# A macaron layer on eight cores: smaller query copies ahead of the first keys, value products between projections, zero matmuls in head 0's step

## The chip, the cores and the metric

One Trainium2 chip, eight cores, one launch. Each core computes its own query rows; no core waits for another. The time is that of the slowest core, in device microseconds. The time before is 175.36 us, the median of three runs (175.19 to 175.86).

## What is computed

A macaron layer over x of 2 x 1024 x 128: half a channel-mixing feed-forward step, attention with 16 heads of 64 and rotary positions under a causal mask, and half a feed-forward step again, each on a layer norm of its input:

```python
x = x + 0.5 * ffn(layernorm(x))      # sigmoid(xr @ W_r.T) * (relu(xk @ W_k.T)**2 @ W_v.T), mixes x with the row before
x = x + attention(layernorm(x))      # softmax(rope(q) @ rope(k).T / 8, causal) @ v @ wo.T + bo, 16 heads
x = x + 0.5 * ffn(layernorm(x))
```

## The kernel before

Four cores share a batch element. Each takes 8 pieces of 33 query rows (264 columns) and all 1024 keys. Every product that feeds the softmax is made of a rounded head and a rest, so that it keeps its precision: `QS`/`KS` hold heads and rests for the first scores (`first_scores`, L934, masks L945), `QB`/`KB` the crossed parts and the shift by the row maximum for the second scores (`second_scores`, L958).

The program is written out engine by engine; semaphores order it, and every engine executes its list in order.

- **Projections.** The 16 heads are four groups of four. A group has three units: its queries, and its keys in two halves. A unit has two fills on TensorE (`project`, L920), each read by two VectorE products with the rotary tables (`products`, L696, into `rt`). GpSimd adds them (`rotate`, L442), ScalarE rounds the sum (`round_unit`, L544), GpSimd makes the rest (L446). Unit (0, 2) takes a quick way over TensorE and VectorE. The two groups of the start are `FIRST_UNITS`; the units of later groups lie in the steps of heads 1 to 3 and 5 to 7.
- **Stacking.** SyncE issues all copies. For a group of four heads it stores the queries to a scratch in HBM (L328), waits, and loads them as `QS` rows twice (L337, L338) and `QB` (L339). Then, head by head, come four copies to `KS` (L358) and two to `KB` (L361). `KS` is a ring of five slots. Behind head 3 stand the stores and the load of the residual (L371 to L375), and only then the queries of heads 4 to 7 and head 4's keys.
- **Value products.** `wvo` holds the value and output weights. GpSimd takes the first column from all of them (L452 to L458), TensorE multiplies four heads at a time (`value_products`, L892), ScalarE copies the result to `VO` (L574). The four groups use banks 3 and 4 in turn, which head 1's first scores need.
- **A head.** First scores in three parts, maxima on ScalarE and VectorE (`begin_max`, `maximum`, L720), transposes (L974), reduction (L725), a row transpose (L980), the shift into `QB` (L735), second scores, exponentials (L561), weighing (`weigh_tokens`, L996), copy (L568), output products (`project_out`, L1013), sum (L750). In TensorE's list the step of head h holds h's second scores, head h-1's weighing, the last part of head h+1's first scores, the first two parts of head h+2's, head h+1's transposes and head h-2's output products.
- **Zero matmuls.** `keep_busy` (L830) multiplies zeros of 512 columns into a free bank, at places of the start and the end.

Of the kernel before, what the change touches and what calls it, by code (L numbers as in the profile page):

```python
# [14 lines left out]
ALU = mybir.AluOpType  # L15
# [59 lines left out]
FIRST_UNITS = [(g, u) for g in range(2) for u in range(UNITS)]  # L75
FIRST_FILLS = 2 * len(FIRST_UNITS)
QUICK_UNIT = (0, 2)

# [16 lines left out]
def score_no(h, part):  # L95
    return 3 * h + part
# [11 lines left out]
def macaron(nc, x_in, halo_in, w_in, b_in, wv_in, wo_in, bv_in, bo_in, rope_k_in, rope_q_in, wr_t, wk_t, wv_t, mu_in,  # L108
            mask_in, tiles_in, first_in, out):
    ctx = ExitStack()  # L110
    with ctx:
# [3 lines left out]
        def sem(name):  # L115
            return ctx.enter_context(nc.semaphore(name))
# [114 lines left out]
        q_stored = sem("q_stored")  # L231
        q_loaded = [sem(f"q_loaded{a}") for a in range(2)]
        k_loaded = [sem(f"k_loaded{a}") for a in range(K_RING)]
        kb_loaded = [sem(f"kb_loaded{a}") for a in range(K_RING)]
# [64 lines left out]
        def _(sp):  # L299
# [23 lines left out]
            def stack_queries(g):  # L323

                sp.wait_ge(part_rests_ready, 2 * pool_units(g, UNIT_Q))
                for h in range(QUAD):
                    rows = slice(HALF * h, HALF * (h + 1))
                    sp.dma_start(q_dram[g, h].rearrange("a p n -> p a n"),  # L328
                                 parts_q[rows, :, :]).then_inc(q_stored, 16)
                sp.wait_ge(q_stored, 16 * QUAD * (g + 1))  # L330
                if g >= 2:

                    sp.wait_ge(shifted, score_no(QUAD * (g - 1), 0))
                slots = slice(QUAD * (g % 2), QUAD * (g % 2 + 1))
                heads = q_dram[g, :, 0:2].rearrange("h a p n -> (a p) h n")
                rests = q_dram[g, :, 2:4].rearrange("h a p n -> (a p) h n")
                sp.dma_start(QS[0:DK, slots, :].bitcast(F32), heads).then_inc(q_loaded[g % 2], 16)  # L337
                sp.dma_start(QS[DK:P, slots, :].bitcast(F32), heads).then_inc(q_loaded[g % 2], 16)  # L338
                sp.dma_start(QB[0:DK, slots, :].bitcast(F32), rests).then_inc(q_loaded[g % 2], 16)  # L339

            def stack_keys(h):
# [8 lines left out]
                for a in range(4):  # L350
# [5 lines left out]
                    elif h % QUAD == 0 and a == 2:  # L356
                        sp.wait_ge(part_rests_ready, 2 * pool_units(g, UNITS - 1))
                    sp.dma_start(KS[HALF * a:HALF * (a + 1), slot, :].bitcast(F32),  # L358
                                 parts_k[rows, g % 2, a, :]).then_inc(k_loaded[slot], 16)
                for a in range(2):  # L360
                    sp.dma_start(KB[HALF * a:HALF * (a + 1), slot, :].bitcast(F32),  # L361
                                 parts_k[rows, g % 2, a, :]).then_inc(kb_loaded[slot], 16)

            for g in range(QUADS):
                stack_queries(g)
                for h in range(QUAD * g, QUAD * (g + 1)):
                    stack_keys(h)
                if g == 0:

# [13 lines left out]
        def _(pool):  # L383
# [52 lines left out]
            def rotate(g, u):  # L436
# [7 lines left out]
                for half in range(2):  # L444
# [5 lines left out]
            rotate(0, 1)  # L450
            pool.wait_ge(value_weights_loaded, 48)
            pool.tensor_copy(wv_first[:, :], wvo[:, 0, :, 0]).then_inc(value_weights_ready, 1)  # L452
            pool.wait_ge(value_weights_ready, 1)
            pool.tensor_tensor(wvo[:, 0, :, :], wvo[:, 0, :, :],
                               wv_first[:, :].unsqueeze(2).to_broadcast([DK, H, E]),
                               ALU.subtract).then_inc(value_weights_ready, 1)
            pool.wait_ge(value_weights_ready, 2)
            pool.tensor_copy(wvo[:, 0, :, 0], bv[:, :]).then_inc(value_weights_ready, 1)  # L458
            for unit in FIRST_UNITS[3:]:
# [16 lines left out]
        def _(act):  # L476
# [42 lines left out]
            for g in range(2, QUADS):  # L519
                act.activation(ws[:, 0, g, :], w_raw[:, g * 4 * P:(g + 1) * 4 * P],  # L520
                               ACT.Copy).then_inc(weight_heads_ready, 1)
            for g in range(3):
                n = BLOCKS if g == 0 else CHUNK
                act.wait_ge(transposed, 3 + g + 1)
                act.activation(query_columns(0, g), query_tokens(g), ACT.Copy).then_inc(query_heads_ready, 1)
                act.activation(xs[:, 0, GROUP_COLS[g]], PS[:, g, 0:n], ACT.Copy).then_inc(token_heads_ready, 1)

            def round_unit(g, u):
# [40 lines left out]

            for unit in FIRST_UNITS[:-2]:  # L570
                round_unit(*unit)
            def copy_value_products(g):
                act.wait_ge(vo_summed, g + 1)
                act.activation(VO[:, QUAD * g:QUAD * (g + 1), 0:E],  # L574
                               PS[:, 3 + g % 2, :].rearrange("p (h e) -> p h e", e=E), ACT.Copy).then_inc(vo_ready, 1)

            copy_value_products(0)
            copy_value_products(1)
            begin_max(0)
            copy_value_products(2)  # L580
            copy_value_products(3)
# [26 lines left out]
        def _(dve):  # L608
# [71 lines left out]

            def products(g, u, half):

# [11 lines left out]
                table = rope_q[:, :, :] if u == UNIT_Q else rope_k[:, :, (u - 1) * CHUNK:u * CHUNK]  # L694
                for k in ((0, 1), (1, 0))[half]:
                    dve.scalar_tensor_tensor(out=rt[:, n % 2, 2 * half + k, cols], in0=PS[:, fill_bank(fill), cols],  # L696
# [64 lines left out]
            for part in range(3):  # L761
                maximum(0, part)
            products(*FIRST_UNITS[-1], 0)
            reduce_max(0)
            shift_rows(0)
            maximum(1, 0)
            maximum(1, 1)
# [47 lines left out]
        def _(pe):  # L815
# [69 lines left out]
            def value_products(g):  # L885
                if g == 0:
                    pe.wait_ge(value_weights_ready, 3)
                if g >= 2:
# [34 lines left out]
            def first_scores(h, part):  # L923
# [3 lines left out]
                if part == 0:  # L927
                    pe.wait_ge(k_loaded[slot], 16 * 4 * (h // K_RING + 1))
                    pe.wait_ge(q_loaded[h // QUAD % 2], 16 * 3 * (h // Q_RING + 1))
                if n >= SCORE_BANKS:  # L930
# [17 lines left out]
            def second_scores(h):  # L948

                slot = h % K_RING  # L950
                if h == 0:
                    pe.wait_ge(ones_loaded, 16)
                pe.wait_ge(kb_loaded[slot], 16 * 2 * (h // K_RING + 1))
                pe.wait_ge(aux_ready, h + 1)
# [74 lines left out]
            for unit in FIRST_UNITS:  # L1029
                for half in range(2):  # L1030
                    if unit == (1, UNIT_Q) and half == 1:
                        sum_quickly()
                    project(*unit, half)
            value_products(0)
            value_products(1)
            pe.wait_ge(mask_ready, 2)
            pe.wait_ge(quick_rests_ready, 2)
            for part in range(3):
                first_scores(0, part)
            value_products(2)  # L1040
            transpose_max(0)
            value_products(3)
            pe.wait_ge(vo_ready, QUADS)
            first_scores(1, 0)
            max_rows(0)
            first_scores(1, 1)
            for h in range(H):
# [5 lines left out]
                if h + 1 < H:  # L1053
                    first_scores(h + 1, 2)
                if h in UNIT_AT:
                    project(*UNIT_AT[h], 1, h)
                if h:
                    weigh_tokens(h - 1, (1,))
                if h + 2 < H:
                    first_scores(h + 2, 0)  # L1060
                if h + 1 < H:
                    transpose_max(h + 1)
                if h:
                    weigh_tokens(h - 1, (2,))
# [129 lines left out]
```

## Time and profile before

| | |
|---|---|
| median of three runs | 175.36 us |
| profiled execution, its own time | 174.93 us |
| its span on the slowest core (core 7) | 173.1 us |
| spans of cores 0 to 7 | 170.2, 170.7, 169.7, 171.7, 172.9, 172.5, 171.0, 173.1 us |
| mean granted TensorE clock, cores 5 and 7 | 0.926, 0.951 |
| busy: TensorE, VectorE, GpSimd, ScalarE | 155.0, 113.9, 66.2, 61.6 us |

The profile is that of one execution, on its slowest core. Times in it count from the first instruction. The busy share of TensorE says little by itself: at half clock the same matmuls count twice as long. What a change in one stretch is worth is read from the waits of that stretch.

### The profile page before, as it was taken

The numbers are of one execution on the slowest core, as the hardware profiler recorded it, in microseconds if no ns is written. First come the engines' busy times: TensorE is split into PE (matmuls) and PEld (weight loads), VectorE is DVE, ScalarE is ACT, GpSimd is POOL, SyncE is SP. The second block draws the span as 40 slices with busy tenths as digits, with TensorE's granted clock in tenths as the row PEclk, the third lists the DMA queues.
The fourth block names the chain that finished last, engine by engine and source line by source line (L and its number), as shares of the span: only waits on it lengthen the run. The fifth ranks groups of instructions, "written<-read, shape, count | busy, mean of one in ns | idle before, by whom it ended". The sixth has DMA issues, their size and how long they took to land.

```text
span 173.1 us, 3074 instructions; the slowest of 8 cores (169.7 to 173.1 us)
## 1 busy us (share of the span) xinstructions
PE 155.0 (90%) x1021; PEld 127.6 (74%) x1021; DVE 113.9 (66%) x344; ACT 61.6 (36%) x139; POOL 66.2 (38%) x82
## 2 busy tenths in 40 slices
PE   7499977779687889999999999999999999998991
PEld 2164763445366769989999999999999999997560
DVE  1651578796928375579977889977667776634422
ACT  3051350315051754134266224256243432334020
POOL 6420354689991465305588305388000000000200
PEclk9999999999997555899999999999999999999999
DMA  3999930005999934999949699748769700000001
GB/s 96 203 227 227 436 115 0 0 0 127 225 229 240 224 103 114 236 229 226 202 128 227 149 214 209 171 119 190 171 140 212 166 4 0 0 4 0 0 0 31
DMA packets 12852, 24.21 MB, mean 140 GB/s; under 512 B 2731, under 2 KB 8982, under 8 KB 12453
## 3 DMA queue, kind: packets, MB, share of 16 engines
q1 hardware_dynamic: 12837, 24.02, 58.8%
q8 instruction: 8, 0.13, 0.4%
q14 instruction: 7, 0.06, 0.1%
HBM read 8.93 MB, written 2.43 MB: 66 GB/s over the span
## 4 chain that ended last, share of the span: by engine, by line
PE 68%; DVE 12%; DMA 7%; POOL 5%; SPq 3%; issue 3%; ACT 1%; DVEq 0%; POOLq 0%
PE PS L996 22%; PE PS L958 8%; PE PS L934 8%; PE PS L1013 7%; PE PS L920 5%; PE PS L974 4%; DMA KS<-parts_k 3%; DMA X<-in_x 2%; DVE early L720 2%; PE PS L830 2%; POOL rstd L399 2%; DVE X L658 2%; PE PS L945 2%; DVE bn L611 2%; PE PS L862 1%
## 5 line engine op out<-in xcount | busy, mean ns | idle before, releaser
L996 PE MATMUL PS<-early,XN 128*128 128x264 f32 (+7 forms) x256 | 46.4, 316 | 0.0
L720 DVE TENSOR_TENSOR early<-PS,early 128x231 f32<-128x231 f32 (+6 forms) x112 | 32.8, 293 | 12.3 <-PE PS L945 9.3
L996 PEld LDWEIGHTS PS<-early,XN 128*128 128x128 f32 x256 | 38.0, 193 | 2.0
L934 PE MATMUL PS<-QS,KS 128*128 128x264 f32 (+7 forms) x128 | 27.6, 321 | 1.5 <-DMA KS<-parts_k 0.8
L442 POOL TENSOR_TENSOR rt<-rt 128x512 f32<-128x512 f32 (+1 forms) x22 | 23.3, 1081 | 10.4 <-DVE rt L696 10.4
L561 ACT ACTIVATE early<-PS 128x496 f32<-128x496 f32 (+1 forms) x48 | 20.8, 502 | 14.8 <-PE PS L958 14.8
L696 DVE SCALAR_TENSOR_TENSOR rt<-PS,b_all,rope_k 128x512 f32<-128x512 f32 x32 | 22.2, 743 | 1.9 <-PE PS L920 1.6
L934 PEld LDWEIGHTS PS<-QS,KS 128*128 128x128 f32 x128 | 21.3, 208 | 2.2 <-ACT VO L574 1.0
L446 POOL TENSOR_TENSOR parts_k<-rt,parts_k 128x512 f32<-128x512 f32 x14 | 17.6, 1274 | 12.9 <-ACT parts_k L544 12.9
L958 PE MATMUL PS<-QB,KB 67*128 67x264 f32 (+7 forms) x128 | 18.7, 291 | 0.4 <-DVE QB L735 0.4
L552 ACT ACTIVATE early<-PS 128x264 f32<-128x264 f32 x16 | 6.3, 391 | 33.7 <-PE PS L945 33.7
L958 PEld LDWEIGHTS PS<-QB,KB 67*128 67x128 f32 x128 | 17.3, 208 | 0.6 <-issue 0.6
L920 PE MATMUL PS<-xs,ws 128*128 128x512 f32 x48 | 14.7, 421 | 1.9 <-DVE rt L696 1.9
L470 POOL TENSOR_TENSOR var_eps<-mv,eps 88x3 f32<-88x3 f32 x1 | 0.2, 189 | 42.0 <-DVE mv L796 42.0
L1013 PE MATMUL PS<-VO,Y 128*88 128x130 f32 x96 | 15.4, 284 | 0.8 <-ACT Y L568 0.5
L830 PE MATMUL PS<-filler 128*128 128x512 bf16 x48 | 14.3, 447 | 1.1 <-POOL filler L384 1.1
L750 DVE SCALAR_TENSOR_TENSOR XQ<-PS,recip,XQ 88x128 f32<-88x128 f32 x48 | 13.8, 341 | 1.0 <-POOL XQ L466 0.5
L725 DVE TENSOR_REDUCE neg_max<-PS 88x3 f32<-88x384 f32 x16 | 8.8, 553 | 8.1 <-PE PS L974 8.1
L1013 PEld LDWEIGHTS PS<-VO,Y 128*88 128x88 f32 x96 | 11.0, 158 | 1.3 <-issue 0.6
L920 PEld LDWEIGHTS PS<-xs,ws 128*128 128x128 f32 x48 | 7.8, 189 | 4.9 <-DVE rt L696 4.2
L945 PE MATMUL PS<-mask_bf,ident_bf 128*128 128x66 bf16 (+3 forms) x80 | 11.0, 205 | 0.0
L446 POOL TENSOR_TENSOR parts_q<-rt,parts_q 128x264 f32<-128x264 f32 x8 | 5.8, 744 | 12.5 <-ACT parts_q L544 12.5
(105 smaller groups left out, 195.9 us busy)
## 6 DMA issues: line engine op xcount, KB each, us to landing
KS<-parts_k SPq DMA_DIRECT2D x64, 128.0 KB, 3.3
KB<-parts_k SPq DMA_DIRECT2D x32, 128.0 KB, 3.0
q_scratch<-parts_q SPq DMA_DIRECT2D x16, 132.0 KB, 2.3
QS<-q_scratch SPq DMA_DIRECT2D x8, 264.0 KB, 4.3
rope_k<-in_rope_k SPq DMA_DIRECT2D x1, 2048.0 KB, 15.7
QB<-q_scratch SPq DMA_DIRECT2D x4, 264.0 KB, 5.1
rt<-in_w SPq DMA_DIRECT2D x1, 1024.0 KB, 7.5
rope_q<-in_rope_q SPq DMA_DIRECT2D x1, 528.0 KB, 11.5
```

Source lines behind the costliest of these rows:

```text
L442: pool.tensor_tensor(place[:, 2 * half, :], place[:, 2 * half, :], place[:, 3 - 2 * half, :], ALU.add).then_inc(sums_ready, 1)
L446: pool.tensor_tensor(unit_parts(g, u, 2 + half), place[:, 2 * half, :], unit_parts(g, u, half), ALU.subtract).then_inc(part_rests_ready, 1)
L561: act.activation(PT[:, h % 2, PART_START[part]:PART_START[part] + n], PS[:, bank_of(h, part), 0:n], ACT.Exp).then_inc(exps_ready, 1)
L696: dve.scalar_tensor_tensor(out=rt[:, n % 2, 2 * half + k, cols], in0=PS[:, fill_bank(fill), cols], scalar=b_all[:, g, what:what + 1], in1= ...
L720: dve.tensor_tensor(place, PS[:, bank_of(h, part), start:start + cols_of(b)], place, ALU.max).then_inc(max_steps, 1)
L830: pe.matmul(PS[:, bank, :], filler[:, 0:P], filler[:, :], start=True, stop=True)
L920: done = pe.matmul(place, weights[:, a, :], tokens[:, b, :], start=(n == 0), stop=(n == 2))
L934: pe.matmul(bank[:, start:start + cols_of(b) + extra(b)], KS[:, slot, b * P:(b + 1) * P], QS[:, h % Q_RING, b * PITCH - extra(b):], start= ...
L945: done = pe.matmul(place, ident_bf[:, :], moving, start=False, stop=False, skip_group_check=True)
L958: done = pe.matmul(bank[:, start:start + cols_of(b) + extra(b)], KB[:, slot, b * P:(b + 1) * P], QB[:, h % Q_RING, b * PITCH - extra(b):], ...
L996: done = pe.matmul(PS[:, Y_BANK, b * PITCH:NQ], XN[:, b, :], PT[:, h % 2, col:col + cols_of(b)], start=(b == 0), stop=(b == PARTS[2][-1][0]))
L1013: done = pe.matmul(PS[0:QT, out_bank(h), t * OUT_PITCH:(t + 1) * OUT_PITCH], Y[:, h % 2, t * QT:(t + 1) * QT], VO[:, h, :], start=True, st ...
```

## The change

It has four parts. `FIRST_HEADS` is 2: the queries of heads 0 and 1 are loaded by themselves, ahead of head 0's keys; `QB` of all four heads and the queries of heads 2 and 3 come behind head 1's `KS` keys. ScalarE, not GpSimd, centres the value weights, head by head. The four groups of value products stand between the last projections, behind them and behind head 0's first scores. TensorE gets zero matmuls at five places: two ahead of head 0's first scores, four ahead of its transposes, and four, two and three in its step. `stack_keys` keeps the copies to `KS`, `stack_keys_again` has those to `KB`. One of VectorE's products is moved behind head 0's shift.

```diff
+                if g == 0:
+                    load_first_queries(slice(0, FIRST_HEADS), first_queries_loaded)
+                    return
...
+            def load_first_queries(heads, loaded):
+                source = q_dram[0, heads, 0:2].rearrange("h a p n -> (a p) h n")
+                for rows in (slice(0, DK), slice(DK, P)):
+                    sp.dma_start(QS[rows, heads, :].bitcast(F32), source).then_inc(loaded, 16)
...
             for g in range(QUADS):
                 stack_queries(g)
-                for h in range(QUAD * g, QUAD * (g + 1)):
+                if g == 0:
+                    for h in range(FIRST_HEADS):
+                        stack_keys(h)
+                    stack_keys_again(0)
+                    sp.dma_start(QB[0:DK, 0:QUAD, :].bitcast(F32), q_dram[0, :, 2:4].rearrange("h a p n -> (a p) h n")
+                                 ).then_inc(first_rests_loaded, 16)
+                    load_first_queries(slice(FIRST_HEADS, QUAD), q_loaded[0])
+                    stack_keys_again(1)
+                for h in range(QUAD * g + (FIRST_HEADS if g == 0 else 0), QUAD * (g + 1)):
                     stack_keys(h)
+                    stack_keys_again(h)
...
-            pool.wait_ge(value_weights_loaded, 48)
-            pool.tensor_copy(wv_first[:, :], wvo[:, 0, :, 0]).then_inc(value_weights_ready, 1)
-            pool.tensor_tensor(wvo[:, 0, :, :], wvo[:, 0, :, :],
-                               wv_first[:, :].unsqueeze(2).to_broadcast([DK, H, E]),
-                               ALU.subtract).then_inc(value_weights_ready, 1)
-            pool.tensor_copy(wvo[:, 0, :, 0], bv[:, :]).then_inc(value_weights_ready, 1)
...
+            def center_values(heads):
+                for h in heads:
+                    act.activation(wvo[:, 0, h, :], wvo[:, 0, h, :], ACT.Identity,
+                                   bias=wv_first[:, h:h + 1]).then_inc(value_weights_ready, 1)
...
             for g in range(3):
...
+                if g == 0:
+                    act.activation(wv_first[:, :], wvo[:, 0, :, 0], ACT.Copy,
+                                   scale=-1.0).then_inc(value_weights_ready, 1)
+                    act.wait_ge(value_weights_ready, 1)
+                    center_values(range(0, 2))
+                elif g == 2:
+                    center_values(range(2, H))
+            act.wait_ge(value_weights_ready, 1 + H)
+            act.activation(wvo[:, 0, :, 0], bv[:, :], ACT.Copy).then_inc(value_weights_ready, 1)
...
-            for unit in FIRST_UNITS[:-2]:
+            for unit in FIRST_UNITS[:-3]:
                 round_unit(*unit)
...
             copy_value_products(0)
             copy_value_products(1)
+            round_unit(*FIRST_UNITS[-3])
+            copy_value_products(2)
             begin_max(0)
-            copy_value_products(2)
             copy_value_products(3)
...
-            products(*FIRST_UNITS[-1], 0)
+            products(*FIRST_UNITS[-1], 0, slice(0, 1))
             reduce_max(0)
             shift_rows(0)
+            products(*FIRST_UNITS[-1], 0, slice(1, 2))
...
                     project(*unit, half)
-            value_products(0)
-            value_products(1)
+                    if (unit, half) == (FIRST_UNITS[-2], 0):
+                        value_products(0)
+                    elif (unit, half) == (FIRST_UNITS[-1], 0):
+                        value_products(1)
+            value_products(2)
+            keep_busy(2, 2)
...
                 first_scores(0, part)
-            value_products(2)
+            value_products(3)
+            pe.wait_ge(vo_ready, 3)
+            keep_busy(4, 3)
             transpose_max(0)
-            value_products(3)
-            pe.wait_ge(vo_ready, QUADS)
             first_scores(1, 0)
             max_rows(0)
+            pe.wait_ge(vo_ready, QUADS)
             first_scores(1, 1)
...
                     first_scores(h + 1, 2)
+                if h == 0:
+                    pe.wait_ge(products_ready, 2 * (FIRST_FILLS - 1))
+                    keep_busy(4, PROJ_BANK)
...
                     first_scores(h + 2, 0)
+                if h == 0:
+                    keep_busy(2, PROJ_BANK)
                 if h + 1 < H:
                     transpose_max(h + 1)
+                if h == 0:
+                    keep_busy(3, PROJ_BANK)
```

## Rows read from the trace of the kernel before

**Rows 1.** The page, core 7: span, and granted TensorE clock in 40 slices

```profile
span 173.1 us, 3074 instructions; the slowest of 8 cores (169.7 to 173.1 us)
...
PEclk9999999999997555899999999999999999999999
```

**Rows 2.** Chain that ended last: start us, us, what

```profile
45.92 4.80 DMA KS<-parts_k
...
161.13 3.67 PE PS L830 x17
```

**Rows 3.** Timeline of TensorE, 48 to 62 us: start, us, instruction, idle before

```profile
48.10 2.05 PE L892 MATMUL PS<-parts_k 64*128 64x128 f32 x16
...
50.97 0.47 PE L934 MATMUL PS<-QS,KS 128*128 128x264 f32 x2 [0.82 <-DMA KS<-parts_k]
...
55.30 2.07 PE L892 MATMUL PS<-parts_k 64*128 64x128 f32 x8
...
59.68 1.89 PE L958 MATMUL PS<-QB,KB 67*128 67x264 f32 x8
```

**Rows 4.** Stretches of core 7: busy of each engine, clock, DMA share, GB/s

```profile
50.60:53.90 3.30, 2.46 (x21) 2.22 (x21) 1.58 (x5) 1.01 (x3) 2.02 (x2) 1.00 1.05 235
54.00:57.30 3.30, 2.79 (x11) 2.20 (x11) 2.19 (x5) 0.06 (x1) 0.00 (x0) 0.50 1.05 233
```

**Rows 5.** Timeline of SyncE's queue: start, us, copies issued

```profile
42.04 0.67 SPq L337 DMA_DIRECT2D QS<-q_scratch  x1
...
59.01 0.57 SPq L371 DMA_DIRECT2D x_scratch<-X  x1
...
69.04 2.46 SPq L358 DMA_DIRECT2D KS<-parts_k  x4
```

**Rows 6.** Copies to KS issued 69 to 71.5 us: issue ns, starts, landing

```profile
L358 SPq DMA_DIRECT2D KS<-parts_k x4: 573/582/594, 69.0 to 70.9; - x4
...
DMA to landing us min/median/max: 4.9/4.9/5.0
```

**Rows 7.** Timeline of TensorE, 65 to 82 us

```profile
65.59 1.89 PE L958 MATMUL PS<-QB,KB 67*128 67x264 f32 x8
...
72.20 0.51 PE L974 MATMUL PS<-ident,early 128*88 128x128 f32 x3
...
74.21 1.06 PE L958 MATMUL PS<-QB,KB 67*128 67x264 f32 x8 [0.21 <-DVE QB L735]
...
78.55 0.50 PE L934 MATMUL PS<-QS,KS 128*128 128x264 f32 x2
...
80.57 0.88 PE L1013 MATMUL PS<-VO,Y 128*88 128x130 f32 x6
...
81.20 1.07 PE L958 MATMUL PS<-QB,KB 67*128 67x264 f32 x8
```

**Rows 8.** Timeline of GpSimd and VectorE, 43 to 56 us

```profile
43.49 3.60 POOL L454 TENSOR_TENSOR parts_k<-parts_k,wv_first 64x2048 f32<-64x2048 f32 x1
...
52.04 2.41 DVE L720 TENSOR_TENSOR early<-PS,early 128x231 f32<-128x231 f32 x7 [3.56 <-PE PS L945]
...
54.37 1.40 DVE L696 SCALAR_TENSOR_TENSOR rt<-PS,b_all,rope_k 128x512 f32<-128x512 f32 x2
```

**Rows 9.** Timeline of ScalarE, 30 to 37 us

```profile
30.16 0.28 ACT L525 ACTIVATE xq<-PS 128x128 fp32r<-128x128 f32 x1 [3.95 <-PE PS L824]
...
31.68 0.28 ACT L525 ACTIVATE xq<-PS 128x128 fp32r<-128x128 f32 x1 [0.76 <-PE PS L824]
31.86 0.59 ACT L526 ACTIVATE xs<-PS 128x512 fp32r<-128x512 f32 x1
36.26 0.42 ACT L544 ACTIVATE parts_q<-rt 128x264 fp32r<-128x264 f32 x1 [3.81 <-POOL rt L442]
```

**Rows 10.** Stretches of core 6 and of core 3, columns as in rows 4

```profile
10.80:14.00 3.20, 3.20 (x4) 0.92 (x4) 0.17 (x1) 0.39 (x2) 0.00 (x0) 0.50 0.98 199
...
8.00:14.40 6.40, 5.82 (x16) 3.46 (x16) 2.45 (x11) 2.22 (x5) 0.91 (x4) 0.50 0.97 214
```

## What I expect, and why

> **What bounds the kernel now.** I read the page first: the TensorE row of the busy times, then the clock row under the forty slices. The reader is to see that the clock stands at its full level except in four slices in the middle, 52 to 71 us [rows 1]. Then the chain that ended last, around that stretch: until 46 us it runs over the query heads' path through the scratch in HBM, then over the copy that brings head 0's keys (4.80 us from issue to landing) [rows 2]. The timeline of TensorE shows what follows: value products of groups 0 and 1 from 48.10 (2.05 us for sixteen records), a wait for the keys, scores of head 0 at 50.97, and from about 54 us the same kinds of record at half speed: eight records of value products take 2.07 us, as long as sixteen before [rows 3]. The table of stretches gives the clock beside it: 1.00 until 53.9, 0.50 from 54.0 [rows 4]. These are the 2.4 and the 1.2 GHz level. From 74 us to the end TensorE is the bound, step after step. So 48 to 74 us is where time can be won: waits of TensorE for keys, for VectorE's maxima and for ScalarE's copy, and a half clock over all of it.
>
> The last view is SyncE's queue, and it decides this forecast. From 42.04 us it does nothing but issue: 27 copies until 59.01 us, (59.01 - 42.04) / 27 = 0.63 us each; then the residual's trip through HBM, the stores and loads of the queries of heads 4 to 7, and head 4's keys from 69.04 us [rows 5]. Nothing in that stretch but the first copies waits for a compute engine: two waits are for its own transfers. Head 4's last key piece is issued at 70.9 and lands 4.9 us later, at 75.8 [rows 6]. TensorE takes them up at 78.55 [rows 7]. The slack is 2.75 us.
>
> **The change part by part.**
>
> *Queries and keys.* Ahead of head 0's keys stand now two copies of half the size instead of three full ones, and 264 KB instead of 792. The last key piece is issued 0.6 us earlier and has two thirds less in front of it; I put its landing at 48.4 us instead of 50.7. The price is in the same queue: five query copies instead of three ahead of the residual's store. If each costs 0.6 us as the full ones did (0.67 for the first) [rows 5], all behind them is 1.2 us later; if a half-size copy costs half, nothing. I take 0.6.
>
> *Value weights.* GpSimd loses 0.2 + 3.60 + 0.2 us at 43.2 [rows 8]. ScalarE gains three small activations at 26 us, where it then idles for 3.9 us (cover enough), and fourteen of 64x128 plus a copy between the end of its last token copy, 32.45, and the rounding of the first queries, 36.26 [rows 9]. Price of one: at least 0.18 us (start to start of the 128x128 and the next in that group), at most 0.28 us (that one's full duration). Fourteen are 2.5 to 3.9 us, and 0.3 for the last copy and its wait; done at 35.2 to 36.6. I take the upper price, since these have one operand more: the rounding is 0.35 us late, and with it everything that SyncE does from 42.04 on. The Trainium skill ("ScalarE: Activation LUTs", section on what ACT_TABLE_LOAD costs) says that an activation with a bias from memory takes about 280 ns + 0.833 ns a column and overlaps the next by 93 ns; that is an estimate of 0.29 us each and 0.6 us late. GpSimd's freed time brings nothing: ScalarE rounds unit (1,0) only behind its value copies, at 48.6 instead of 48.16, so GpSimd's rests come no sooner.
>
> *Value products in the waits.* Groups 0 and 1 (1.03 us each at full clock, half of the 2.05) go behind projections that wait for VectorE anyway. Group 0 fits; group 1 ends about 0.7 us after the last projection could have started. Group 2 (1.03) and two zero matmuls (0.22 each: seventeen took 3.67) [rows 2] follow, so head 0's scores start at 50.3 instead of 50.97: 0.7 us won. Group 3 and four zero matmuls lie under VectorE's 2.41 us of maxima [rows 8]. Behind the transposes stands no longer a group of products (2.07) and ScalarE's copy (0.6). The maxima end at 53.8. From a head's transposes to its second scores the first step at full clock takes 2.0 us (72.20 to 74.21) [rows 7]: the second scores of head 0 at 55.8 instead of 59.68 [rows 3], 3.9 us won. The one product of VectorE that is now ahead of the reduction (0.70, half of 1.40) [rows 8] lies under the transposes; the other comes behind the shift.
>
> *First head's step.* It is bound by VectorE: product 0.7, the seven maxima of head 1 2.41 like head 0's, two products 1.40 [rows 8]; from the shift's end at 55.7 that is 60.2. Two us later come head 1's second scores: 62.2 instead of 65.59 [rows 7]. The other seven zero matmuls (1.5 us) lie in TensorE's waits for that. Head 1's step took 8.62 us, 5.3 of them at half clock; head 2's step, at full clock, 6.99 with 0.88 of output products that head 1's has not [rows 7]. So head 1's step would be 6.1 us, and half clock costs (8.62 - 6.1) / 5.3, about 0.45 us per us. Head 2's step begins at 68.3 and reaches head 4's first scores 4.34 us on (78.55 - 74.21), at 72.6: six us early.
>
> *What is late next.* Head 4's keys. They land at 75.8 + 0.6 + 0.35 = 76.8 us. TensorE, whose program is in this order, stands 4.2 us; behind the wait are queued head 3's transposes, the rest of head 1's weighing and head 3's second scores, and VectorE's maxima of head 4 wait for it. Of six us 78.55 - 76.8 = 1.75 are left. No later keys bind: head 5's come about 3.5 us behind head 4's and are wanted 7 us behind.
>
> *The clock after that wait.* The clock fell in this run at 53.9, after a stretch in which TensorE was busy 2.46 of 3.30 us [rows 4]; a stand of over 4 us is emptier than that. I expect the half level after it. How long: two short half-clock stretches of this execution hold through 3.2 us (core 6) and 6.4 us (core 3), both early and with TensorE busy all or nearly all of them [rows 10]; the one in the middle was 17. I take 4.5 us of work, at 0.45: 2.0 us lost; the bounds are 1.4 and 2.9, and nothing if the clock holds. The Trainium skill ("TensorE: Matmul & The Clock Gate", on why this matters) tells to leave no idle gaps of this kind between bursts of matmuls; it speaks against this change, and the rows above agree.
>
> Sum: -1.75 + 2.0 = +0.25 us on a span of 173.1. The profiled execution took 174.93, 1.83 more than its span, and the median is 0.43 above that: 175.36 + 0.25 = 175.6.
>
> **The rivals.**
> 1. *The wait is there, the clock holds,* or it was at half before, so that TensorE comes late and waits little. The gain is then the full 1.2 to 2.0 us: 173.7. For it: the clock differs from core to core (mean 0.926 on core 5, 0.951 on core 7). Against it: a 4 us stand.
> 2. *No wait at head 4's keys.* Then six us are won: 169.5. It needs SyncE's queue to be four us faster, and no row gives that; its two waits for its own transfers are 4 us together.
> 3. *Slower: the half clock lasts.* If it holds over 8 us of work or more, it costs 3.6 us, and -1.75 + 3.6 = +1.9 gives 177.2. It decides from 6 us of half-clock work on (2.7 - 1.75 is over half a per cent). For it: the long stretch here, while TensorE was 2.8 of 3.3 us busy in part of it [rows 4]. Against it: head 2's and 3's steps are denser.
> 4. *ScalarE late by more.* At the page's price the keys are another 0.25 us late: 175.9; I give that a tenth.
> 5. *The change doesn't do what it says:* the zero matmuls don't keep the clock, it falls at 57 us, and head 0's and 1's steps run at half clock. TensorE then reaches head 4 at 75 to 77 and hardly waits: 174.0 to 174.6, in part under rival 1.
>
> **How the numbers follow.** The forecast has 0.45, rival 1 with the better part of 5 0.27, rival 2 0.05, rival 3 0.13, rival 4 0.10. Likeliest: 175.6, its own range 174.4 to 177.1 (penalty 1.4 to 2.9, queue 0 to 1.2, both at one end). The 8-in-10 range takes in rival 1 and part of 3 and leaves out rival 2: 173.3 to 177.0. A measurement here tells about 0.5% (0.9 us) from no change. Faster by more than that is rival 1 and 2 and the edge of the forecast: 0.37; slower is rival 3 and the forecast's upper part: 0.27; within, 0.36.
>
> **What would show it.** In the profile of the changed kernel: head 0's first scores at 50.3 and no wait for keys; second scores of head 0 near 56 and of head 1 near 62; full clock through 54 to 60; residual store issued near 60; then one wait of TensorE of 3 to 5 us on KS near 72.5, ended near 77, and a half clock behind it; from there steps as before. The forecast is wrong if that wait is under 1 us, if the clock row shows no half level after it, or if SyncE reaches head 4's keys before 69.

## The result, and the profile after

The kernel became slower: 179.75 us against 175.28 (medians of four runs each, 179.39 to 180.35 against 174.59 to 175.86), a ratio of 1.0259 with an interval of 1.0201 to 1.0317. The forecast was 175.6 us with a range up to 177.0. Here and below a ratio leaves out the executions that are more than 1.5% above the fastest of their kernel, or in which one die is longer at a lower clock, while a median and a range take in all of them. The profiled execution took 180.35 us; its spans reach from 171.2 us (core 5) to 178.3 (core 3). On core 7, the slowest one before, the span is 176.6 instead of 173.1.

The page after is of core 3. Its clock row, forty slices of 4.46 us, answers to [rows 1]:

```profile
span 178.3 us, 3123 instructions; the slowest of 8 cores (171.2 to 178.3 us)
...
PEclk9957999997999999965589999999999999999999
...
L975 PE MATMUL PS<-QS,KS 128*128 128x264 f32 (+7 forms) x128 | 27.0, 314 | 4.1 <-DMA KS<-parts_k 4.0
```

On this core the dip at 52 to 71 us is gone, and a new one stands at 76 to 94 us. (The short ones near 9 to 18 and 40 to 45 us are 6.8 and 3.4 us long.) The last row names what is new ahead of it: TensorE sat idle 4.0 us in front of first scores, and a copy of keys ended that.

The timeline of TensorE on core 7, so that it can be laid beside [rows 3, 7]:

```profile
50.48 0.57 PE L975 MATMUL PS<-QS,KS 128*128 128x264 f32 x2
...
52.98 1.04 PE L865 MATMUL PS<-filler 128*128 128x512 bf16 x4
...
56.15 1.06 PE L1000 MATMUL PS<-QB,KB 67*128 67x264 f32 x8 [0.21 <-DVE QB L769]
...
58.07 1.87 PE L865 MATMUL PS<-filler 128*128 128x512 bf16 x4
...
62.94 1.06 PE L1000 MATMUL PS<-QB,KB 67*128 67x264 f32 x8 [0.21 <-DVE QB L769]
...
69.01 1.06 PE L1000 MATMUL PS<-QB,KB 67*128 67x264 f32 x8 [0.21 <-DVE QB L769]
...
77.37 0.50 PE L975 MATMUL PS<-QS,KS 128*128 128x264 f32 x2 [3.73 <-DMA KS<-parts_k]
...
81.63 1.90 PE L1000 MATMUL PS<-QB,KB 67*128 67x264 f32 x8
...
91.71 1.07 PE L1000 MATMUL PS<-QB,KB 67*128 67x264 f32 x8
```

The L1000 rows are the second scores of heads 0, 1, 2, 3 and 4. TensorE is 5.2 us ahead of before at head 2's (69.01 against 74.21), 1.2 us ahead when it may go on behind the new wait (77.37 against 78.55), and 0.4 us behind at head 3's (81.63 against 81.20) [rows 7]. The costly step is head 3's: 91.71 - 81.63 = 10.08 us. In the kernel before it took 88.23 - 81.20 = 7.03 us, from [rows 7] and this row of the same timeline:

```profile
88.23 1.07 PE L958 MATMUL PS<-QB,KB 67*128 67x264 f32 x8
```

The stretches of the same core say why; columns as in [rows 4]:

```profile
54.00:57.30 3.30, 2.52 (x21) 2.17 (x20) 2.83 (x7) 3.02 (x6) 2.51 (x2) 1.00 1.02 233
57.50:60.70 3.20, 3.20 (x14) 1.93 (x15) 2.58 (x8) 0.70 (x3) 1.05 (x1) 0.50 0.84 181
...
74.00:77.80 3.80, 0.43 (x4) 0.39 (x5) 0.34 (x1) 0.00 (x0) 0.00 (x0) 1.00 1.04 220
78.00:88.00 10.00, 10.00 (x43) 9.24 (x42) 5.39 (x15) 2.83 (x7) 4.86 (x5) 0.50 1.01 217
88.20:100.00 11.80, 11.77 (x101) 11.35 (x100) 9.45 (x28) 6.03 (x14) 7.50 (x6) 1.00 0.57 135
```

Full clock at 54 us, where it was 0.50 before [rows 4]; then a half level all the same, from 57.4 to 60.8 us, so that four zero matmuls at 58.07 take 1.87 us where four at 52.98 took 1.04; TensorE nearly empty from 74.00 to 77.80; then 10.0 us at the half level with TensorE busy for all of them. Core 3, the slowest, has the longest of these:

```profile
78.30:90.50 12.20, 12.20 (x50) 11.19 (x51) 6.00 (x16) 2.88 (x7) 4.87 (x5) 0.50 1.00 225
```

From its start to its end this half level is 10.2 us long on six cores, 6.8 on core 5 (the fastest, span 171.2) and 13.7 on core 3 (76.8 to 90.5, the first 1.3 still within the stand). The shorter one in head 0's step, 3.4 us long, is on five cores (0, 1, 4, 5 and 7), where before the change all eight cores had one of 17.1 us or more. Cores 2 and 3 have one of 3.4 us from 38 and 39 us on, a place where no core of the kernel before leaves the full level.

SyncE's queue on core 7, and ScalarE's part ahead of it, answer to [rows 5, 9]:

```profile
42.39 1.31 SPq L351 DMA_DIRECT2D QS<-q_scratch  x2
43.74 4.94 SPq L370 DMA_DIRECT2D KS<-parts_k  x8
...
50.63 1.25 SPq L351 DMA_DIRECT2D QS<-q_scratch  x2
...
56.88 3.27 SPq L370 DMA_DIRECT2D KS<-parts_k  x4
...
61.43 0.57 SPq L397 DMA_DIRECT2D x_scratch<-X  x1
...
70.44 2.46 SPq L370 DMA_DIRECT2D KS<-parts_k  x4
```

```profile
32.41 4.20 ACT L542 ACTIVATE parts_k<-parts_k,wv_first 64x128 f32<-64x128 f32 x14
36.64 0.23 ACT L559 ACTIVATE parts_k<-bv 64x16 f32<-64x16 f32 x1
36.77 0.72 ACT L577 ACTIVATE parts_q<-rt 128x264 fp32r<-128x264 f32 x2
```

Four half-size query copies cost 1.31 + 1.25 = 2.56 us, 0.64 each: as much as a full one. Between the first copy and the residual's store lie 61.43 - 42.39 = 19.04 us instead of 16.97 [rows 5]. Of head 4's four key copies, which take 2.46 us from 70.44 on, the last is issued at 72.3, and lands 5.0 us later, at 77.3.

### The profile page after: what moved, and what is told of

It reads as the page before. It is cut to its first block, busy times and chain, and to the rows that moved or that the text cites. A ratio compares the mean times of both kernels' runs of the same rounds, so it can differ in the third digit from the quotient of the medians.

```text
span 178.3 us, 3123 instructions; the slowest of 8 cores (171.2 to 178.3 us)
## 1 busy us (share of the span) xinstructions
PE 158.2 (89%) x1036; PEld 128.7 (72%) x1036; DVE 114.3 (64%) x344; ACT 66.3 (37%) x157; POOL 62.4 (35%) x79
## 3 DMA queue, kind: packets, MB, share of 16 engines
q1 hardware_dynamic: 12869, 24.02, 57.4%
HBM read 8.93 MB, written 2.43 MB: 64 GB/s over the span
## 4 chain that ended last, share of the span: by engine, by line
PE 62%; SPq 12%; DVE 8%; DMA 8%; ACT 4%; POOL 3%; issue 2%; DVEq 0%; POOLq 0%
PE PS L1038 20%; PE PS L1055 7%; PE PS L1000 7%; PE PS L975 6%; SPq L370 6%; PE PS L955 4%; PE PS L1066 3%; DMA KS<-parts_k 3%; PE PS L1016 3%; SPq L378 3%; DMA X<-in_x 2%; ACT parts_k L542 2%; PE PS L865 2%; POOL rstd L425 2%; DMA q_scratch<-parts_q 2%
## 5 line engine op out<-in xcount | busy, mean ns | idle before, releaser
L1038 PE MATMUL PS<-early,XN 128*128 128x264 f32 (+7 forms) x256 | 47.4, 321 | 0.0
L1038 PEld LDWEIGHTS PS<-early,XN 128*128 128x128 f32 x256 | 39.2, 198 | 2.2
L975 PEld LDWEIGHTS PS<-QS,KS 128*128 128x128 f32 x128 | 20.6, 199 | 5.0 <-DMA KS<-parts_k 4.3
L1000 PE MATMUL PS<-QB,KB 67*128 67x264 f32 (+7 forms) x128 | 17.9, 283 | 0.8 <-DVE QB L769 0.8
L865 PE MATMUL PS<-filler 128*128 128x512 bf16 x63 | 17.3, 412 | 1.1 <-POOL filler L410 1.1
L1000 PEld LDWEIGHTS PS<-QB,KB 67*128 67x128 f32 x128 | 16.6, 200 | 1.2 <-issue 1.2
L1055 PE MATMUL PS<-VO,Y 128*88 128x130 f32 x96 | 16.1, 293 | 0.8 <-ACT Y L601 0.5
L955 PE MATMUL PS<-xs,ws 128*128 128x512 f32 x48 | 16.1, 452 | 0.5 <-DVE rt L730 0.4
L865 PEld LDWEIGHTS PS<-filler 128*128 128x128 bf16 x63 | 6.0, 104 | 7.0 <-issue 1.7
L955 PEld LDWEIGHTS PS<-xs,ws 128*128 128x128 f32 x48 | 8.6, 207 | 3.0 <-DVE rt L730 2.1
```

The lines of the kernel that those rows point to most:

```text
L865: pe.matmul(PS[:, bank, :], filler[:, 0:P], filler[:, :], start=True, stop=True)
L955: done = pe.matmul(place, weights[:, a, :], tokens[:, b, :], start=(n == 0), stop=(n == 2))
L975: pe.matmul(bank[:, start:start + cols_of(b) + extra(b)], KS[:, slot, b * P:(b + 1) * P], QS[:, h % Q_RING, b * PITCH - extra(b):], start= ...
L1000: done = pe.matmul(bank[:, start:start + cols_of(b) + extra(b)], KB[:, slot, b * P:(b + 1) * P], QB[:, h % Q_RING, b * PITCH - extra(b):], ...
L1038: done = pe.matmul(PS[:, Y_BANK, b * PITCH:NQ], XN[:, b, :], PT[:, h % 2, col:col + cols_of(b)], start=(b == 0), stop=(b == PARTS[2][-1][0]))
L1055: done = pe.matmul(PS[0:QT, out_bank(h), t * OUT_PITCH:(t + 1) * OUT_PITCH], Y[:, h % 2, t * QT:(t + 1) * QT], VO[:, h, :], start=True, st ...
```

## The experiments

Eleven kernels. The kernel before ran beside each; its medians were 175.51 to 175.75 us.

**Two that take the new wait, or its effect, away.** The first leaves the wait and fills it; the second makes head 4's keys earlier.

```
                 if h:
                     weigh_tokens(h - 1, (1,))
+                if h == 2:
+                    pe.wait_ge(exps_ready, score_no(4, 0) - SCORE_BANKS + 1)
+                    keep_busy(18, bank_of(4, 0))
                 if h + 2 < H:
                     first_scores(h + 2, 0)
```

> The changed kernel with 18 zero matmuls of 512 columns (about 3.9 us) ahead of head 4's first scores, where TensorE stood 4 us for its keys. They delay nothing that is ready. Theory A, the loss is the half clock behind the stand (10 to 14 us of it, about 4 to 5 us lost): head 4's first scores start at the same moment, the clock stays at its full level, the steps of heads 2 and 3 end 4 to 5 us sooner, 174 to 175.5 us. Theory B, the loss comes from the late queue and from ScalarE's extra work, the clock costs little: 179 to 180 us as before.

Measured: 176.53 us, ratio 1.0023 (0.9996 to 1.005). Its profiled execution is one in which two cores lost the clock (180.16 us; the executions that the ratio counts lie at 175.2 to 176.5). The two, cores 0 and 6, are on different dies, whose median spans are alike (171.8 and 171.4 us), and that makes it the best comparison of all: one execution has both cases. Stretches of core 0 and then of core 4:

```profile
75.00:79.50 4.50, 2.66 (x14) 1.16 (x11) 0.00 (x0) 0.00 (x0) 0.00 (x0) 1.00 1.04 232
79.70:89.70 10.00, 10.00 (x45) 9.26 (x44) 5.17 (x14) 2.88 (x7) 4.85 (x5) 0.50 0.94 212
```

```profile
72.00:78.00 6.00, 4.01 (x29) 2.52 (x26) 1.09 (x3) 1.35 (x4) 0.68 (x1) 1.00 0.90 200
78.00:88.00 10.00, 9.97 (x80) 9.37 (x79) 8.50 (x26) 4.33 (x10) 7.63 (x8) 1.00 0.91 211
```

Eighteen zero matmuls were too short: 1.8 us (core 0) and 2.0 us (core 4) of the wait stayed. On core 0 the clock fell behind it, on core 4 it held, with the same program and almost the same wait. In ten microseconds the one did 45 records of matmul and the other 80. The spans are 178.3 and 170.4 us. Core 0 took up the keys at 79.22 us and core 4 at 75.96, which is 3.3 of these 7.9 us; the other 4.7 lie behind the keys, up to head 4's second scores (93.57 - 79.22 = 14.35 us against 85.64 - 75.96 = 9.68). Of the five other cores that kept the clock, none waited longer than 0.8 us.

```
                 for h in range(QUAD * g + (FIRST_HEADS if g == 0 else 0), QUAD * (g + 1)):
                     stack_keys(h)
                     stack_keys_again(h)
-                if g == 0:
+                    if h == QUAD:
...
-                    sp.wait_ge(residual_updated, 3)
+                        sp.wait_ge(residual_updated, 3)
...
```

> The changed kernel with the residual's two stores, the wait for them and its load moved from ahead of head 4's queries to behind head 4's keys in SyncE's queue. Head 4's keys are issued about 3 us earlier. Theory A: TensorE's wait shrinks from 4 to about 1 us, the clock mostly holds, 171.5 to 174 us. Theory B (what is late at head 4 is not set by SyncE's queue, or the half clock has another cause): 178 to 180 us.

Measured: 173.19 us, ratio 0.9881 (0.9827 to 0.9934). The residual's two stores and its load stand behind head 4's keys here. The waits for keys over the whole of core 2, the slowest (171.3 us), and its clock:

```profile
PE PS L975 <- DMA KS<-parts_k: 2.1, 2, 1.6
```

```profile
61.00:169.00 108.00, 102.06 (x794) 92.71 (x792) 74.74 (x229) 39.41 (x93) 31.24 (x30) 1.00 0.59 132
```

At head 4's keys core 2 waits 0.5 us (0 to 1.3 over the cores); its other wait, 1.6 us, is at 102.75 us, and there is no half level from 61 to 169 us. The computation is the same and so is the number of copies; 6.6 us went with their order alone.

**The wait filled to its end.** The same edit as in the first, with 26 zero matmuls instead of 18.

> As the first run, but 26 zero matmuls (5.6 us) ahead of head 4's first scores in place of 18. In the first run the half clock stayed away on six cores; on two TensorE still stood 1.8 us after the zeros and ran 10 us at half clock (spans 178 us against 169.5 to 172.6). Theory A: 26 leave at most 0.5 us of standing, no core falls behind it, every span is 170 to 174 us (the zeros may overshoot by 1 to 1.5 us), 174 to 175.5 us. If the six cores held by chance of their timing and not by the zeros, some core again is at 177 or more.

Measured: 176.23 us, ratio 1.0035 (1.0005 to 1.0064); no core waits for keys there and none falls behind it. Core 4:

```profile
70.00:78.00 8.00, 7.95 (x43) 4.90 (x43) 3.31 (x7) 0.04 (x1) 0.00 (x0) 1.00 1.08 225
78.00:90.00 12.00, 11.94 (x97) 11.04 (x95) 9.57 (x27) 5.67 (x14) 8.06 (x8) 1.00 0.91 209
```

This undoes 3.5 us of the loss (179.75 to 176.23) with nothing but work that computes nothing. It isn't faster than before, as head 4's first scores come no sooner: they begin at 76.3 to 79.6 over the cores, against 75.2 to 78.6 before the change. The zeros take the place of the wait and now run up to the keys or past them.

**The zero matmuls of the first head's step taken out of the changed kernel.**

```
-                if h == 0:
-                    pe.wait_ge(products_ready, 2 * (FIRST_FILLS - 1))
-                    keep_busy(4, PROJ_BANK)
...
-                if h == 0:
-                    keep_busy(2, PROJ_BANK)
...
-                if h == 0:
-                    keep_busy(3, PROJ_BANK)
```

> The changed kernel without the nine zero matmuls (four, two and three) in head 0's step. Theory A: they lie in waits and cost nothing themselves; without them the clock is lower in the steps of heads 0 and 1, TensorE reaches head 4's keys 1 to 3 us later and waits that much less, the time is 177 to 180 us. Theory C, the nine lie on the path: 2 us faster for 9 x 0.22 us, with the wait at head 4 unchanged in its end, which then still gives 179.5: so no gain either; only a changed clock behind the wait can move the time.

A miss: 176.28 us (174.01 to 178.68, ten executions), ratio 0.9973 (0.9928 to 1.0019), where 177 to 180 was expected. The five executions that the ratio counts have a median of 174.54. Core 5 of the fastest:

```profile
54.20:67.60 13.40, 11.62 (x51) 10.39 (x52) 7.45 (x21) 3.80 (x9) 6.20 (x6) 0.50 0.59 142
67.80:90.00 22.20, 21.82 (x173) 20.18 (x171) 17.85 (x49) 9.29 (x24) 11.41 (x12) 1.00 0.92 205
```

Without the nine zeros the clock falls at 54 to 59 us on all eight cores and stays down for 10.2 us (six cores) or 13.7 (two); TensorE then comes to head 4 late, waits 0 to 1.6 us, and no half level follows. In the slower executions one or two cores lie well behind the rest (176.7 us against at most 172.7 in the slowest); no trace of them was kept, so what held these cores up isn't shown. With the zeros, in the changed kernel, the clock falls in the same place on five cores, for 3.4 us. So the zeros don't keep the full level there, but they make the half level short or spare it, and that is what brings TensorE to the keys too early.

**The two parts of the change ahead of that, each put alone into the kernel before.** First the order of the query and key copies, then the centring on ScalarE (the edits are those parts of the change).

> The kernel before with the new order of copies alone (queries of heads 0 and 1 first, the rest behind head 1's keys). Theory A: head 0's first scores 0.8 us earlier, head 4's keys about 1 us later but still ahead of TensorE (slack 2.75 us before), so no wait there: 174.2 to 175.4 us. Theory B, the two additional copies in the queue are what costs: 176.5 us or more.

Measured: 174.42 us, ratio 0.9945 (0.9914 to 0.9977). Head 0's first scores on core 4 of this kernel, and of the kernel before, which waited for keys there (0.5 to 1.6 us over the cores):

```profile
50.17 0.50 PE L966 MATMUL PS<-QS,KS 128*128 128x264 f32 x2
```

```profile
50.79 0.47 PE L934 MATMUL PS<-QS,KS 128*128 128x264 f32 x2 [0.54 <-DMA KS<-parts_k]
```

> The kernel before with only the centring moved from GpSimd to ScalarE, as in the changed kernel. Theory A: first queries 0.3 to 0.5 us later, head 4's keys as much, no stand there: within 0.5 us of before, at most 176. Theory D: 177 us or more.

Measured: 175.83 us, ratio 1.0015 (0.998 to 1.005): no difference that can be told. So the first part alone is worth about 1 us (175.51 - 174.42), the second nothing, and neither makes the kernel slow. The centring on ScalarE has one effect that the forecast had no term for: in this kernel five of eight cores are at the half level for 3.4 us between 36 and 43 us, as cores 2 and 3 of the changed kernel are, and none in the kernel before.

**The activations split around ScalarE's first two roundings,** so that the first queries are rounded 0.4 us sooner.

```
-            for unit in FIRST_UNITS[:-3]:
-                round_unit(*unit)
+            round_unit(*FIRST_UNITS[0])
+            center_values(range(2, 9))
+            round_unit(*FIRST_UNITS[1])
+            center_values(range(9, H))
...
```

> The changed kernel, but the fourteen activations that centre the value weights stand seven behind the rounding of the first queries and seven behind that of the first keys, where ScalarE idles 2.5 and 2.3 us, not ahead of both. Theory A (the loss is the stand at head 4's keys and the half clock behind it): the queue is 0.3 us earlier and the dip of the clock near 38 us is gone on the cores that had it, but the stand is still about 4 us and the half clock follows: 178 to 179.7 us. Theory D (ScalarE's late rounding is the main cause): 175.5 to 177 us.

Measured: 178.69 us, ratio 1.0158 (1.0115 to 1.0201). The number came near what was expected, and by another way. Core 3:

```profile
47.30:71.00 23.70, 23.55 (x90) 17.14 (x90) 11.08 (x26) 8.53 (x16) 11.72 (x12) 0.50 0.79 179
71.20:90.00 18.80, 18.33 (x141) 16.99 (x140) 15.38 (x41) 6.02 (x16) 7.22 (x8) 1.00 1.02 224
```

On five cores the clock fell at 43 to 47 us, 24 us of half clock, and these had no stand at head 4 because they came late; core 5 kept its clock until then, stood 4.0 us, and had its half level from 75.4 to 85.7. Cores 0 and 7 had two short half levels of 3.4 us, stood 2.0 and 1.5 us at head 4 and kept the clock behind that; they are among the fastest (172.0 and 171.5 us). The split isn't an improvement.

**A stand made in the kernel before.** Ten copies of 128 KB into a scratch, ahead of the residual's store:

```
                 if g == 0:
+                    for k in range(10):
+                        sp.dma_start(spare[k], x_in[:, 0:2, :].rearrange("p t e -> p (t e)")).then_inc(spare_stored, 16)
```

> The kernel before with ten copies of 128 KB into an unused scratch in SyncE's queue behind head 3's keys, 6.1 us of issue and nothing else. Theory A: head 4's keys land near 82 us, 3.4 us behind the moment at which TensorE wants them (78.5), it stands that long, the clock falls to half for 7 to 14 us behind it, and the time grows by 3.4 + 3 to 5 us, to 181.5 to 184 us. Theory B (a stand costs only its own length): 178.8 us.

Measured: 188.26 us, ratio 1.0708 (1.066 to 1.0755). The stand came out at 8.7 us (7.3 to 8.7 over the cores) instead of the 3.4 it was built for (the residual's load was issued 7 us behind its stores), so this doesn't measure a 4 us stand; it shows what a longer one does. The wait and the stretches of core 7:

```profile
PE PS L938 <- DMA KS<-parts_k: 9.6, 2, 8.7
```

```profile
70.00:79.00 9.00, 6.34 (x46) 5.54 (x45) 5.58 (x13) 2.07 (x5) 1.45 (x2) 1.00 0.45 114
79.20:96.10 16.90, 10.86 (x46) 10.05 (x47) 5.23 (x15) 2.88 (x7) 4.85 (x5) 0.50 1.01 221
96.30:110.00 13.70, 13.67 (x117) 13.21 (x115) 10.82 (x33) 6.39 (x15) 7.81 (x7) 1.00 0.55 128
```

TensorE began again at 85.24; of the 16.9 us at the half level 10.9 are work (96.1 - 85.24). Over the eight cores 10 to 12 us at the half level lie behind the stand here too, in a kernel that has none of the change.

**Both: the change, and the queue mended.** The residual's copies behind head 4's keys as above, and the stores of heads 4 to 7's queries ahead of head 3's keys:

```
                 for h in range(QUAD * g + (FIRST_HEADS if g == 0 else 0), QUAD * (g + 1)):
+                    if h == QUAD - 1:
+                        store_queries(1)
                     stack_keys(h)
```

> The kernel of the second run (residual behind head 4's keys), and the stores of the queries of heads 4 to 7 issued ahead of head 3's keys, so that the 1.9 us in which SyncE waits for them pass under its issues. Theory A: head 4's keys another 2 us earlier, no wait for them on any core, 171.5 to 173 us. If head 4's keys no longer bind there, as their wait of 0.3 to 1.6 us says they do still, it is 0.5 to 1.5 us faster than that run (173.2); otherwise the same.

Measured: 171.41 us (170.98 to 171.98, six runs), ratio 0.9765 (0.9732 to 0.9797): faster than both kernels. The page (core 6), and stretches of core 7:

```profile
span 169.0 us, 3123 instructions; the slowest of 8 cores (165.5 to 169.0 us)
```

```profile
54.00:60.00 6.00, 4.52 (x35) 3.25 (x34) 5.16 (x13) 3.62 (x7) 3.14 (x3) 1.00 0.91 211
60.00:90.00 30.00, 28.45 (x223) 26.13 (x222) 23.05 (x65) 12.78 (x30) 17.71 (x17) 1.00 0.84 192
```

No core waits over 0.2 us for keys. Core 7 has the full level throughout 54 to 90 us; on six of the other seven cores, core 5 apart, a half level of 3.4 us remains in head 0's step, and no core has another between 62 and 165 us. The moved residual has a price of its own: its load is issued late (71.07 us on core 4), VectorE waits 1.0 to 2.6 us for GpSimd's step on it, and TensorE for VectorE, up to 1.3 us in head 3's step.

**The same two moves in the kernel before,** and, after it, **the best kernel without the nine zeros** of the first head's step.

> The kernel before with the two moves in SyncE's queue of the 171.4 us kernel (residual behind head 4's keys, stores of the queries of heads 4 to 7 ahead of head 3's keys) and nothing of the change. Theory A: head 4's keys did not bind there (2.75 us of slack), so it is within 0.5 us of before: the 4 us won are the change's own, freed of the stand. The other theory, the order of copies is what gains: 172 to 173.5 us.

Measured: 175.22 us, ratio 1.0 (0.997 to 1.003). The same two moves in the kernel before are worth nothing: there head 4's keys had 2.75 us of slack. So the 4 us come from the change and the new order together.

> The 171.4 us kernel without the nine zero matmuls of head 0's step. Theory A: there the clock is at half for 10 us near 55 to 68 (as in the run without them before), which costs 2 to 3 us now that no stand behind it swallows them: 173 to 174.5 us. If they only fill waits and the clock does not need them: 171 to 171.5 us.

Measured: 173.63 us, ratio 0.9884 (0.9836 to 0.9932). Taking the nine zeros out of the best kernel costs 173.63 - 171.41 = 2.2 us, and the long half level is back, here on core 3:

```profile
58.00:68.00 10.00, 8.13 (x35) 7.14 (x36) 5.54 (x16) 3.13 (x6) 4.95 (x4) 0.50 0.95 226
```

It is 10.2 us long on seven cores and 13.7 on core 3. In the changed kernel the same removal gained 3.5 us (179.75 to 176.28; 5.2 by the executions that the ratio counts). Whether nine zeros help or hurt was decided 20 us later in the queue.

## Why the prediction was wrong, step by step

- **Ahead of head 4: right in the times, but not in the clock.** Head 0's first scores 50.48 (50.3 forecast) with no wait for keys, second scores of head 0 at 56.15 (55.8) and head 1 at 62.94 (62.2), head 2's step from 69.01 (68.3). Head 0's gain was 59.68 - 56.15 = 3.5 us (3.9). TensorE came to the wait at 77.37 - 3.73 = 73.6 (72.6). The full clock through 54 to 60 wasn't there: core 7 was at 0.50 from 57.4 to 60.8, and four more cores for as long. Head 0's step took 62.94 - 56.15 = 6.79 us there, against 6.15 on the three cores that kept the clock (58.47 - 52.32 on core 6), so the dip cost 0.6 us, and the stand behind it swallowed that.
- **The stand at head 4's keys: right in place and size.** 3.73 us on core 7, 4.00 on core 3, 3.1 to 4.3 over the cores, against 4.2. That a gain of five to six us is cut to the slack of a queue is confirmed by moving the keys: with them early the wait and the loss both go, and the time falls to 173.19 and 171.41.
- **The queue: the term was too small.** I took 0.6 us for the five query copies where the bounds were 0 and 1.2. A half-size copy cost the full 0.64 us, so the upper bound was true (two more copies are 1.3). Another 0.8 us came at head 3's key copies (3.27 us for four, 2.43 to 2.5 for the others), which I had not costed. Against that the rest of the queue behind the residual's store took 70.44 - 61.43 = 9.0 us instead of 10.0 [rows 5]. Together, with 0.35 from ScalarE: keys at 77.3 instead of 76.8, TensorE on at 77.37. The gain left was 78.55 - 77.37 = 1.2 us instead of 1.75.
- **ScalarE.** Fourteen activations took 4.20 us, 0.30 each, over the 0.28 that I had as the upper bound. The Trainium skill ("ScalarE: Activation LUTs", on what ACT_TABLE_LOAD costs) gave the estimate of 0.29; by that rule the group takes 4.1 us, and the trace agrees. The first copy of queries is issued 42.39 - 42.04 = 0.35 us later [rows 5], as I had taken it.
- **The clock falls behind the stand: right.** The half level follows it on all eight cores; with the stand filled by 26 zero matmuls the clock stays at 1.00. The Trainium skill ("TensorE: Matmul & The Clock Gate", on why this matters) tells to leave no idle gaps between bursts of matmuls, and the trace agrees: 0.50 behind 3.73 us.
- **How long the half clock lasts: the step that failed.** "I take 4.5 us of work, at 0.45: 2.0 us lost; the bounds are 1.4 and 2.9". It lasted for 10.0 us of work on core 7 and 12.2 on core 3, and 10.2 in all on most cores. The price per microsecond was right, though (8.62 - 6.1) / 5.3 is 0.48 and I had written about 0.45: behind the keys TensorE took 81.63 - 77.37 = 4.26 us to head 3's second scores instead of 81.20 - 78.55 = 2.65, and 10.08 to head 4's instead of 7.03 (88.23 - 81.20 on the same core before): 1.61 + 3.05 = 4.66 us, or 0.47 for each of 10.0 us. The sum becomes -1.2 + 4.7 = +3.5, and core 7's span went from 173.1 to 176.6. Core 3 took up the keys 78.14 - 77.37 = 0.8 us later, and 2.2 us more at half clock make 1.0 at that price: its span is 178.3. That is rival 3 (chance 0.13, "the half clock lasts"), with a larger loss than the 3.6 us I gave it; what I held against it, that head 2's and 3's steps are denser, was no reason: TensorE was busy in 10.00 of 10.00 us and stayed at the half level. I had measured the length on two short stretches near 10 us of the trace [rows 10] and set aside the one of 17 us in the middle, which is of the same kind of work. Where the clock of a profiled kernel fell between 50 and 100 us, it stayed down for 6.8 to 20.5 us, but for 3.4 where the nine zeros of head 0's step lay in it.
- **The other rivals.** Rival 1 (the clock holds) happened on six cores of the kernel with 18 zeros, not in the changed one. Rival 2 needed the queue four us faster, which I said no row gives; two moves in its order gave it (171.41 us). Rival 4 didn't happen: ScalarE's part was 0.35 us, as taken. Rival 5 came true in its first half: with the zeros the clock did fall at 54 to 57 us on five cores. But it was back after 3.4 us, not after head 1's step; without the zeros it took 10.2 to 13.7 us, in two kernels.

**What stays open.** What sets the length of the half level. In head 0's step the nine zeros made 3.4 us of 10.2 to 13.7, but behind head 4's stand TensorE was busy for 10.00 of 10.00 us with real work and stayed down, for 6.8 us on one core, 10.2 on most and 13.7 on another; the kernel with the split activations had 24 us on five cores although the nine zeros lay in it, and 3.4 us at 46 us on two. No experiment put other work behind head 4's stand. Why head 3's key copies are issued 0.8 us slower isn't shown, nor how ScalarE's centring brings the half level near 38 us. And the nine zeros of the first step were only tried as all or none.

## What to carry to other kernels

When a stage in an in-order program becomes faster, follow the engine to the next transfer that it will meet, compare how early it now arrives with the slack of the queue, and mend that queue in the same edit; here the same change was 2.6% slower with the old order behind it and 2.3% faster with two moves of copies. Price a stand of TensorE as the stand plus the half clock behind it, and let that length reach up to the longest stretch which the trace has in the same kind of work: it was 17 us here, 4.5 was assumed, and 10 to 12 came on cores 7 and 3. Read the clock on all cores and in steps finer than the page's slices, where a half level of 3.4 us is easily missed. Zero matmuls that keep a clock or bring it back are worth only what the next wait leaves of them.

## What the runs showed of the hardware

- A stand of 1.8 us was followed by the half level on cores 0 and 6, and one of 2.0 us was not on core 4, in the same execution; another of 2.0 us, on core 0 of the kernel with the split activations, was not either. Stands of 3.1 to 4.3 us were followed by the half level on all eight cores of the changed kernel. The time is the slowest core's, so one core of eight is enough.
- At the half level, with matmuls back to back, the clock didn't come back for 10.0 us (core 7), 12.2 us (core 3), and 10.9 us of work behind the 8.7 us stand.
- Zero matmuls of 512 columns in bfloat16, put into head 4's stand, held the clock: 7.95 us busy of 8.00 and 1.00, where 0.43 of 3.80 was followed by 0.50. Nine of them in head 0's step didn't hold it on five cores, but it came back after 3.4 us, where it took 10.2 to 13.7 us without them.
- SyncE's time to issue a copy didn't depend on its size: 0.64 us with half the queries, 0.60 to 0.67 with all of them, 0.61 for a piece of keys. But four key copies once took 3.27 us where the other fours took 2.43 to 2.5.
